# Decoder layer: the upper diagonal unit first in each pair, added into the lower ones by GpSimd; maximum units and value blocks at other places between the scores

## The edit

The ninth unit of a pair becomes its first (`unit_at` maps the place k in the pair to the unit j). GpSimd selects it first; then, for each head, it selects the lower diagonal tile and adds the upper one to it in `probs`. The separate product for the upper diagonal (`pv_diag`) is gone, and so is its semaphore; what waited for it waits for the value blocks. The value blocks stand behind units 2 and 7 of a pair (before: behind units 1 and 6), the maximum units ahead of units 0, 2, 4 and 6 (before: ahead of 1, 3, 5 and 8).

```diff
+        def unit_at(k):
+            return 2 * HG if k == 0 else k - 1
...
             for n in range(PAIRS):
                 d0 = 2 * n % NT // 2 * P
-                for j in (0, 2, 4, 6):
-                    diag = probs[:, j, d0:d0 + P]
-                    pool.wait_ge(s_p, n * PU + j + 1)
-                    pool.affine_select(out=diag, in_=diag, compare_op=ALU.is_ge, fill=0.0, base=0,
-                                       pattern=[[1, P]], channel_multiplier=-1).then_inc(s_sel, 1)
...
-                pool.wait_ge(s_p, (n + 1) * PU)
                 upper = probs[:, 2 * HG + n % 2, :].rearrange("p (h q) -> p h q", h=HG)
+                pool.wait_ge(s_p, n * PU + 1)
                 pool.affine_select(out=upper, in_=upper, compare_op=ALU.is_ge, fill=0.0, base=-1,
                                    pattern=[[0, HG], [-1, P]], channel_multiplier=1).then_inc(s_sel, 1)
...
+                for h in range(HG):
+                    diag = probs[:, 2 * h, d0:d0 + P]
+                    pool.wait_ge(s_p, n * PU + 2 * h + 2)
+                    link(pool.affine_select(out=diag, in_=diag, compare_op=ALU.is_ge, fill=0.0, base=0,
+                                            pattern=[[1, P]], channel_multiplier=-1))
+                    if h == 0:
+                        pool.wait_ge(s_sel, n + 1)
+                    pool.tensor_tensor(diag, diag, upper[:, h, :], ALU.add).then_inc(s_mg, 1)
...
             for n in range(PAIRS):
-                for j in range(PU):
-                    u = n * PU + j
+                for k in range(PU):
+                    u, j = n * PU + k, unit_at(k)
                     act.wait_ge(s_st, u + 1)
-                    if j == 2 * HG and n >= 2:
-                        act.wait_ge(s_pu, n - 1)
+                    if k == 0 and n >= 2:
+                        act.wait_ge(s_mg, HG * (n - 1))
...
             def pv(gb):
                 g, b = gb // BLKS, gb % BLKS
-                pe.wait_ge(s_p, gb // 2 * PU + gb % 2 * HG + HG)
-                pe.wait_ge(s_sel, gb // 2 * 5 + gb % 2 * 2 + 2)
+                pe.wait_ge(s_p, gb // 2 * PU + gb % 2 * HG + HG + 1)
+                pe.wait_ge(s_mg, 2 * (gb + 1))
...
-            def pv_diag(n):
-                g, b = 2 * n // BLKS, 2 * n % BLKS
-                kt = b // NT * TPB + b % NT // 2
-                d0 = kt % TPB * P
-                pe.wait_ge(s_sel, (n + 1) * 5)
-                for h in range(HG):
-                    last = pe.matmul(PS[h * VW:(h + 1) * VW, 3, d0:d0 + P], v_ext[:, kt, g * HG + h, :],
-                                     probs[:, 2 * HG + n % 2, h * P:(h + 1) * P], start=False, stop=True, skip_group_check=True)
-                last.then_inc(s_pu, 1)
...
-                    max_unit(mu - 1 if behind in (2, 3) else mu)
+                    max_unit(mu - 1 if behind in (2, 3, 4) else mu)
...
-                if UNITS <= mu < NG * NH * UNITS and mu % UNITS == 3:
+                if UNITS <= mu < NG * NH * UNITS and mu % UNITS == 4:
                     max_unit(mu)
...
                 mu = UNITS + MAX_LEAD + 4 * n
+                max_turn(mu)
                 scores(n, 0)
                 early(n, 0)
-                max_turn(mu)
                 scores(n, 1)
                 early(n, 1)
+                max_turn(mu + 1)
+                scores(n, 2)
+                early(n, 2)
                 if n > 0:
                     pv(2 * n - 1)
-                max_late(mu)
-                scores(n, 2)
-                early(n, 2)
-                max_turn(mu + 1)
+                max_late(mu + 1)
                 scores(n, 3)
                 early(n, 3)
-                if n > 0:
-                    pv_diag(n - 1)
+                max_turn(mu + 2)
                 scores(n, 4)
                 early(n, 4)
-                max_turn(mu + 2)
                 scores(n, 5)
                 early(n, 5)
+                max_turn(mu + 3)
                 scores(n, 6)
                 early(n, 6)
-                pv(2 * n)
                 scores(n, 7)
                 early(n, 7)
-                max_turn(mu + 3)
+                pv(2 * n)
                 scores(n, 8)
                 early(n, 8)
             pv(NG * BLKS - 1)
-            pv_diag(PAIRS - 1)
```

More of the change, by code:

```diff
@@ L245, in decoder_layer @@
         s_mT = sem("maxT_ready"); s_sp = sem("shift_split"); s_sh = [sem("shift_loaded_0"), sem("shift_loaded_1")]
-        s_st = sem("scoresT_ready"); s_p = sem("probs_ready"); s_sel = sem("diag_selected")
-        s_pv = sem("pv_block_done"); s_pu = sem("pv_diag_done"); s_ot = sem("oT_taken")
+        s_st = sem("scoresT_ready"); s_p = sem("probs_ready"); s_sel = sem("upper_diag_selected"); s_mg = sem("diag_merged")
+        s_pv = sem("pv_block_done"); s_ot = sem("oT_taken")
         s_o1 = sem("o_rows_ready"); s_o2 = sem("attn_rows_ready"); s_o3 = sem("attnT_psum"); s_o4 = sem("attnT_ready")
@@ L426, in _ @@
             load_early_mask(EM - 1)
-            sp.wait_ge(s_pu, PAIRS)
+            sp.wait_ge(s_pv, NG * BLKS)
             for i in range(NRING):
@@ L531, in _ @@
                 d0 = 2 * n % NT // 2 * P
-                for j in (0, 2, 4, 6):
-                    diag = probs[:, j, d0:d0 + P]
-                    pool.wait_ge(s_p, n * PU + j + 1)
-                    pool.affine_select(out=diag, in_=diag, compare_op=ALU.is_ge, fill=0.0, base=0,
-                                       pattern=[[1, P]], channel_multiplier=-1).then_inc(s_sel, 1)
-                    if early_mask(n, j) is not None:
-                        early_mask_piece(early_mask(n, j))
-                pool.wait_ge(s_p, (n + 1) * PU)
                 upper = probs[:, 2 * HG + n % 2, :].rearrange("p (h q) -> p h q", h=HG)
+                pool.wait_ge(s_p, n * PU + 1)
                 pool.affine_select(out=upper, in_=upper, compare_op=ALU.is_ge, fill=0.0, base=-1,
                                    pattern=[[0, HG], [-1, P]], channel_multiplier=1).then_inc(s_sel, 1)
+                if early_mask(n, 0) is not None:
+                    early_mask_piece(early_mask(n, 0))
+                for h in range(HG):
[6 more added lines that the diff above has]
+                    pool.tensor_tensor(diag, diag, upper[:, h, :], ALU.add).then_inc(s_mg, 1)
+                    if early_mask(n, 2 * h + 2) is not None:
+                        early_mask_piece(early_mask(n, 2 * h + 2))
                 if 0 <= n - QUANT_PAIR < 21:
                     quantize_weight((n - QUANT_PAIR) // 7, (n - QUANT_PAIR) % 7)
-                if early_mask(n, 2 * HG) is not None:
-                    early_mask_piece(early_mask(n, 2 * HG))
                 if n == EARLY_PAIR:
@@ L640, in take_oT @@
             def take_oT(half):
-                act.wait_ge(s_pu, NT // 2 * (half + 1))
+                act.wait_ge(s_pv, NT * (half + 1))
                 act.activation(oT[:, half, :], PS[:, 3, :], ACT.Copy).then_inc(s_ot, 1)
@@ L672, in _ @@
                     act.activation(probs[:, to, :], PS[:, u % 3, :], ACT.Exp).then_inc(s_p, 1)
-                    if j == 3 and n > 0 and n % (NT // 2) == 0:
+                    if k == 3 and n > 0 and n % (NT // 2) == 0:
                         take_oT(n // (NT // 2) - 1)
-                    if early_step(early_slot(n, j)):
-                        attn_step(*early_step(early_slot(n, j)))
+                    if early_step(early_slot(n, k)):
+                        attn_step(*early_step(early_slot(n, k)))
             take_oT(NG * NH - 1)
@@ L879, in masked @@
                     dve.wait_ge(s_o1, NT)
-                    dve.wait_ge(s_pu, PAIRS)
+                    dve.wait_ge(s_pv, NG * BLKS)
                 mk = early_mask_room(n) if n < EM else mring[:, m % NRING, (c % 2) * BANK:(c % 2) * BANK + kw]
@@ L1045, in max_rows, with scores @@
                 pe.transpose(PS[0:UNITS, 4 + 2 * rows_slot(g), 0:P], row_max[:, g * UNITS:(g + 1) * UNITS], ident[:, :]).then_inc(s_mT, 1)
-            def scores(n, j):
-                u = n * PU + j
+            def scores(n, k):
+                u, j = n * PU + k, unit_at(k)
                 gb = 2 * n + j // HG % 2
                 g, b = gb // BLKS, gb % BLKS
-                if j == 0 and gb % NT == 0:
+                if k == 0 and gb % NT == 0:
                     hg = gb // NT
```

## What the kernel has to compute

```python
k_rec = (latent_kv @ W_up_k).reshape(b, s, H, HD).transpose(0, 2, 1, 3)
v_rec = (latent_kv @ W_up_v).reshape(b, s, H, HD).transpose(0, 2, 1, 3)
scores = jnp.einsum('bhqd,bhkd->bhqk', qh, k_rec) / math.sqrt(d)
decay = jnp.exp(-LAMBDA_DECAY * jnp.abs(t[:, None] - t[None, :]))
attn = jax.nn.softmax(scores * decay[None, None, :, :], axis=-1)
out = jnp.einsum('bhqk,bhkd->bhqd', attn, v_rec)
```

## The kernel as it stood

| | |
|---|---|
| median of three runs | 519.12 us |
| the profiled execution's own time | 520.86 us |
| its span in the profile | 519.0 us |
| mean granted TensorE clock | 0.976 |
| TensorE busy | 488.4 us (94%) |
| VectorE busy | 357.0 us (69%) |
| ScalarE busy | 335.2 us (65%) |
| GpSimd busy | 170.7 us (33%) |
| share of TensorE in the chain that ended last | 79%, of it line 1100 2% |

### Profiler output for the unedited kernel

One profiled execution on the slowest core, in us unless ns is written; L12 is line 12 of the kernel. 1 busy time (PEld: TensorE's weight loads), 2 busy tenths in 40 slices (PEclk: granted clock), 3 DMA queues, 4 the chain that ended last, 5 costly groups with the idle time before them and its releaser, 6 DMA issues.

```text
span 519.0 us, 9777 instructions
## 1 busy us (share of the span) xinstructions
PE 488.4 (94%) x3480; PEld 319.3 (62%) x3480; DVE 357.0 (69%) x858; ACT 335.2 (65%) x659; POOL 170.7 (33%) x292
## 2 busy tenths in 40 slices
PE   7349899999999999998997999999999999999997
PEld 6205433333333333333454999999999999899995
DVE  6889988887878787860445446666666776665354
ACT  4634877878787878777667484746646483838521
POOL 6830023544554444423554322141322323210000
PEclk9956999999999999999999999999999999999999
DMA  8987220016002600003169743425242533310000
GB/s 240 299 261 159 53 45 3 2 43 144 3 1 50 135 4 1 3 1 124 37 162 314 240 132 95 124 94 163 79 146 92 156 101 95 116 54 1 6 6 6
DMA packets 27957, 49.22 MB, mean 95 GB/s; under 512 B 4141, under 2 KB 15861, under 8 KB 27333
## 3 DMA queue, kind: packets, MB, share of 16 engines
q1 hardware_dynamic: 27156, 47.87, 32.9%
q0 software_dynamic: 224, 0.54, 0.4%
q10 hardware_dynamic: 528, 0.18, 0.2%
HBM read 43.67 MB, written 4.72 MB: 93 GB/s over the span
## 4 chain that ended last, share of the span: by engine, by line
PE 79%; DVE 12%; ACT 3%; issue 2%; DMA 2%; POOL 1%; SPq 0%; DVEq 0%; POOLq 0%; ACTq 0%
PE banks L980 55%; PE banks L1089 12%; PE banks L1248 8%; DVE banks L807 5%; PE banks L1100 2%; DMA operands<-query_parts 1%; ACT logits L683 1%; DVE logits L883 1%; ACT probs L672 1%; PE banks L1153 1%; DMA query_parts<-operand_parts 1%; PE banks L1301 0%; PE banks L1113 0%; DVE xn L772 0%; ACT pT L693 0%
## 5 line engine op out<-in xcount | busy, mean ns | idle before, releaser
L672 ACT ACTIVATE probs<-banks 128x512 f32<-128x512 f32 x288 | 159.7, 599 | 46.1 <-PE banks L980 40.5
L807 DVE CUSTOM_DVE_ANT_0 banks<-banks,decay 128x1024 f32<-128x1024 f32 x128 | 154.9, 1245 | 29.1 <-PE banks L980 28.5
L980 PE MATMUL banks<-operands 112*128 112x512 bf16 (+4 forms) x736 | 147.8, 332 | 18.5 <-DMA operands<-query_parts 14.4
L980 PEld LDWEIGHTS banks<-operands 115*128 115x128 bf16 (+1 forms) x736 | 55.7, 98 | 123.0 <-ACT probs L672 50.0
L980 PEld LDWEIGHTS banks<-mem,pT 128*128 128x128 f32 (+1 forms) x816 | 105.6, 191 | 7.8 <-ACT pT L693 0.2
L980 PE MATMUL banks<-mem,pT 128*128 128x128 f32 (+1 forms) x816 | 109.5, 276 | 0.0
L693 ACT ACTIVATE pT<-banks 128x512 f32<-128x512 f32 (+1 forms) x104 | 60.4, 581 | 54.5 <-PE banks L1248 54.5
L883 DVE CUSTOM_DVE_ANT_0 logits<-banks,mring 128x512 f32<-128x512 f32 (+1 forms) x85 | 56.1, 668 | 39.3 <-PE banks L980 27.6
L535 POOL TENSOR_SCALAR_AFFINE_SELECT probs<-probs 128x128 f32<-128x128 f32 x128 | 37.1, 293 | 106.3 <-ACT probs L672 104.2
L1089 PE MATMUL banks<-probs,v_ext 128*32 128x512 f32 x512 | 68.2, 605 | 0.1
L1248 PE MATMUL banks<-ident,logits 128*128 128x128 f32 (+1 forms) x408 | 61.7, 273 | 0.0
(11 more groups left out here) (169 smaller groups left out, 496.7 us busy)
## 6 DMA issues: line engine op xcount, KB each, us to landing
mring<-in_mask_BxSxS_ik SPq DMA_DIRECT2D x39, 512.0 KB, 3.6
operands<-key_parts SPq DMA_DIRECT2D x24, 192.0 KB
operands<-query_parts SPq DMA_DIRECT2D x21, 192.0 KB
key_parts<-operand_parts SPq DMA_DIRECT2D x10, 256.0 KB, 3.3
mem<-in_ctx SPq DMA_DIRECT2D x3, 832.0 KB, 9.0
mask<-in_mask_BxSxS_ik SPq DMA_DIRECT2D x9, 256.0 KB, 2.9
pT<-in_mask_BxSxS_ik SPq DMA_DIRECT2D x9, 256.0 KB, 3.1
query_parts<-operand_parts SPq DMA_DIRECT2D x4, 384.0 KB, 5.5
```

What stands on the lines that cost most here:

```text
L672: act.activation(probs[:, to, :], PS[:, u % 3, :], ACT.Exp).then_inc(s_p, 1)
L807: dve.tensor_tensor_reduce(out=rows, in0=rows, in1=decay[:, off:off + S], scale=1.0, scalar=-3.0e38, op0=ALU.mult, op1=ALU.max, accum_out= ...
L980: return pe.matmul(o, a, b, start=start, stop=stop, skip_group_check=alone)
```

## Timing with the edit

Faster: a run takes 0.92% less time than it did.

The changed kernel takes 515.18 us (median of four runs, 514.47 to 515.32) against 519.37 us for the kernel before on the same chip (four runs). The ratio is 0.9908, 95% interval 0.9893 to 0.9923: 4.2 us less, where about 10 were forecast. The two profiled executions lie further apart: the one before took 520.86 us, the one after 514.47. Of the 6.4 us between their spans 1.1 lie ahead of the first value block, 4.4 in the pairs and 0.9 behind them.

The account below looks back on a forecast made before the run. TensorE was taken as the limit where the change acts; 9.1 us from 26 pairs with maxima plus 1.0 from the last six took 519.1 to 509.0 us, set at 509.5, range 506.5 to 515.

Parts of the forecast that it names:

- the sum's main term: TensorE in the 26 pairs with maxima between their scores: each saves the short products' 0.35 us, 9.1 us in all.
- GpSimd and the moved units should stay off the path: In each pair, GpSimd at 4.8 of 6.0 us and later value blocks leave room for merges, so no wait was added.
- The rival that the prediction named: Merges taking 1.4 us, not 0.9: TensorE waits 0.25 us at 64 value blocks, 16 us, about 525 us; slower's chance 0.05.
- The size of TensorE's saving: Eight short products of the upper diagonal removed from TensorE: 0.35 us of each pair.
- The last six pairs: Pairs without maxima, where TensorE has idle time: half of 6 x 0.35 us counted, so 1.0 us saved.
- What lies behind the first value block of the last pair: Stages behind the pairs: begin earlier by as much as was saved and keep their length.

## Review

### Why the prediction was wrong

The forecast was 509.5 us, range 506.5 to 515, from about 10 us of saving; the kernel took 515.18, against 519.37 before. The direction was right, the size was not, and the time lies just outside the range.

**The main cause.** The change takes eight short products of a pair (upper diagonal tiles times values) from TensorE. TensorE did lose the whole of this work, but VectorE's row maxima and ScalarE's exponentials could not follow its new pace, and waits for them took most of the saving back. The stretch in question is 25 pairs of blocks in which TensorE computes scores, maximum units and value products in turn. It took 160.38 us before and 157.43 in the changed kernel. With the row maxima and the exponentials both cut to half width in the changed kernel it took 149.08, 11.3 less than before: that is TensorE's own pace (about 0.5 of the 11.3 is a wait for VectorE that the kernel before had in pair 4). Of the 8.35 us between the changed kernel and this pace, 4.54 came with the maxima alone at half width and 3.13 with the exponentials alone. Most of it does not hang on the new order: with the short products taken out of the kernel before, nothing moved and nothing added on GpSimd, the 25 pairs took 155.02 us, still 5.94 above TensorE's pace. The new places and the additions cost the other 2.41.

**The step that failed** is the sum's main term: 26 pairs with maxima were to give back the whole 0.35 us of the short products each, 9.1 us, on the ground that "GpSimd and the moved units should stay off the path". Pairs 1 to 25 gave 2.95. The prediction stated VectorE's 5.2 us and ScalarE's 5.0 us of a pair as means over 25 us, beside the 6.0 us that would be left, and put no wait for either into the sum. Their work is not spread evenly. One pair in four has five maxima, which pass through two pairs of banks at about 1.2 us each on VectorE; it took 6.81 us before and takes 6.81 after, all of its saving gone, and with half-width maxima it takes 6.36. Another has ScalarE's 0.59 us copy of the output bank among its exponentials and saves 0.14; with half-width exponentials it falls from 6.22 to 5.90. A third, with three maximum units, runs close behind ScalarE, with GpSimd's merges (selection and addition) right after the exponentials, and saves about 0.1. Only the kind with four maximum units and nothing besides saves 0.45 (one such pair 0.37).

**The moved units** cost most where VectorE does something else besides. Three pieces of weight scales, 1.2 us each, stand ahead of a row maximum in pairs 1, 3 and 5, and the maximum unit after the next needs the banks of the maximum that they hold up. In the old order five units of scores, a value block and the short products lay between these two maximum units; in the new order four units and a value block in pairs 1 and 5, and three units alone in pair 3. The three pairs took 20.83 us instead of 19.55. The old order was not free of the cost either: in pair 4 VectorE was still behind, and that pair took 6.92 us before and 6.22 after. With the short products taken out of the kernel before and its order kept, pairs 1, 3 and 5 took 18.63. With the scales moved in the changed kernel ahead of the first maximum of pairs 1, 5 and 9, which follows a long interval with a value block, they took 18.79, and the time fell from 515.18 to 513.43. VectorE's sum of work is the same in both: it was the place, not the amount. Whether it was the place within the pair or the move out of pair 3, which has five maxima, was not separated.

**GpSimd** was judged nearly right. An addition was estimated at 0.45 us and took 0.457. The second, third and fourth merge of a pair end about 0.9 us after their exponentials, as said; the first ends 1.0 to 1.9 us after, as the upper tiles' selection and other work of GpSimd can stand ahead of it. GpSimd was not wholly off the path: without the additions the kernel took 513.56 us, 1.6 less. The rival that the prediction named, 0.25 us at each of 64 value blocks, showed at eight blocks only, with 0.11 to 0.18 us.

**The size of TensorE's saving** was taken too small. From start to start the short products held TensorE for 0.35 us of a pair. Taking them out of the kernel before, in its old order, shortened the pairs with four maximum units and nothing besides by 0.47 (6.37 to 5.90). Why a block costs 0.1 more than its own products was not isolated; one block less also means one change less between the kinds of product. The Trainium skill says (Perfetto Trace Analysis, Identifying the Most-Contended Engine) that matmul busy time is no good measure of how near TensorE is to its limit. This case's trace agrees: in a stretch of 25.00 us busy in 25 us, products that held TensorE for 0.35 us of a pair gave back 0.47 in such a pair.

**The last six pairs**, without maxima, saved 1.42 us for an estimated 1.0, but partly by luck: the estimate was 0.17 for each, and single pairs moved from 0.74 longer (pair 28) to 1.06 shorter (pair 31). What lies behind the first value block of the last pair was forecast to keep its length; it went from 247.87 to 246.94 us.

### What to carry to other kernels

When work is taken from an engine that is busy throughout, the gain is bounded pair by pair by what the next engine has to do in that pair, not by its mean: lay the second and third engine's work of each kind of pair beside the shorter period, and look for the pair with an extra unit, copy or side job. In this kernel a side job of the second engine did least harm ahead of a maximum that followed a long interval (513.43 us instead of 515.18). To see how much of a saving the neighbours eat, halve their work in the changed kernel: if the first engine is then busy nearly throughout (here 24.90 of 25 us), the period that remains is its own.

### What the runs showed of the hardware

GpSimd was busy for 227.8 us after and 170.7 before. VectorE's row maximum, with one operand from an accumulation bank and one from memory, did not suffer: it took 1245 ns before and 1247 after. One operation did. The last of VectorE's four small steps after a finished group of maxima subtracts one tile in memory from another (16x128). It took 0.28 us in every group before. VectorE, then GpSimd, in the changed kernel:

```profile
177.31 0.37 DVE L835 CAST shift_parts<-shift_r 16x128 bf16<-16x128 f32 x1
177.71 0.57 DVE L836 TENSOR_TENSOR shift_parts<-shift_r,shift_parts 16x128 bf16<-16x128 f32 x1
178.21 1.21 DVE L813 CUSTOM_DVE_ANT_0 banks<-banks,decay 128x1024 f32<-128x1024 f32 x1
```

```profile
177.69 0.46 POOL L548 TENSOR_TENSOR probs<-probs 128x128 f32<-128x128 f32 x1
```

It took 0.57 us in all seven groups in which an addition of GpSimd had begun just before, and 0.28 in the one with none beside it; without the additions it was 0.28 in all eight. The Trainium skill says (SBUF — State Buffer, Who interferes with whom) that a VectorE operation with two inputs in SBUF (the memory that both tiles lie in) contends with a GpSimd operation that reads SBUF, and that the order of issue decides which of the two is held up. The trace agrees for the addition: it began at 177.69 us, VectorE's operation at 177.71, and VectorE's was the longer one. Here the 0.29 us cost no time that shows: the pairs with five maxima took 6.81 us with the additions and without.
